# Swapping the walk order of the input products of a GRU and two LSTMs: batch innermost instead of time innermost

### What is the reference?

```python
# block 0: a GRU conditions on cond_1024, then mamba, cond2 attention, experts
x = x + mamba2(gru(cond_1024, x, W_z, U_z, C_z, b_z, W_r, U_r, C_r, b_r, W, U, C, b), ...)
x = x + moe0(cond2_attention(x, cond_1024, ...), ...)
# block 1: an LSTM, attention; an LSTM, experts
x = x + attention(lstm(x, cond_1024, L1_cond_Wx, L1_cond_Wh, L1_cond_b), ...)
x = x + moe1(lstm(x, cond_1024, L1_cond2_Wx, L1_cond2_Wh, L1_cond2_b), ...)

def lstm(x, h0, Wx, Wh, b):
    xW = jnp.einsum('ntd,dg->tng', x, Wx) + b
    def step(carry, xw_t):
        prev_h, prev_c = carry
        i, f, o, g = jnp.split(xw_t + prev_h @ Wh, 4, axis=1)
        i, f, o, g = sigmoid(i), sigmoid(f), sigmoid(o), tanh(g)
        next_c = f * prev_c + i * g
        next_h = o * jnp.tanh(next_c)
        return ((next_h, next_c), next_h)
    _, hs = jax.lax.scan(step, (h0, zeros), xW)
```

### Which lines change?

The four input columns of each sequence are no longer read next to one another. The moving operand is now walked step by step, with the 32 sequences innermost (reads 512 bytes apart), and the output in PSUM is walked in the order in which it lies (32 neighbouring words for each step; for the LSTMs the four steps of three gates stand 96 words apart, as before). Before, the read was innermost over the steps (4 bytes apart in the LSTMs, 8 bytes apart in the GRU) and the write innermost over them too, 96 words apart for three gates of an LSTM and 32 words apart for the fourth and for the GRU. The same values go to the same places.

```diff
@@ def gru_inputs_pe(self, e, g, odd):
-        xq = self.X[:, :, 8 * g + odd:8 * g + 8:2]
+        xq = self.X[:, :, 8 * g + odd:8 * g + 8:2].rearrange("p b s -> p s b")
...
-            mm(e, P.rearrange("p s b -> p b s"), self.gw[:, w, :], xq, False, False)
+            mm(e, P, self.gw[:, w, :], xq, False, False)
@@ def lstm_inputs_pe(self, e, li, q):
-        xq = self.X[:, :, 4 * q:4 * q + 4]
+        xq = self.X[:, :, 4 * q:4 * q + 4].rearrange("p b s -> p s b")
...
         for g in range(4):
-            P = B3[:, :, g, :] if g < 3 else B1[:, :, 0, :]
-            mm(e, P.rearrange("p s b -> p b s"), self.lw[:, g, :], xq, False, False)
+            mm(e, B3[:, :, g, :] if g < 3 else B1[:, :, 0, :], self.lw[:, g, :], xq, False, False)
             yield
```

### What did one profiled run look like?

The page is one execution under the profiler, slowest core; times in us unless marked ns, Lnnn a source line. Parts: engine busy times, 40 slices in busy tenths (PEclk is TensorE's granted clock), DMA queues, the critical chain, the costliest instruction groups (busy, mean ns, idle before and its releaser), DMA issues.

```text
span 2470.8 us, 64609 instructions
## 1 busy us (share of the span) xinstructions
PE 2178.0 (88%) x26681; PEld 1489.0 (60%) x26681; DVE 1754.2 (71%) x4002; ACT 1087.5 (44%) x2881; POOL 455.9 (18%) x791
## 2 busy tenths in 40 slices
PE   7888898898869888887899999958888799999988
PEld 5555444444544545543687787845666578888765
DVE  3443698999657777766777877717878567777776
ACT  2333256666531111113555555444444455555544
POOL 2211000000004242341011111244331111111100
PEclk8999799999786888876999999958999589999999
DMA  2000000000100000002111111016442211111111
GB/s 56 4 4 3 0 1 1 1 1 1 35 15 2 3 2 3 3 2 88 47 38 35 40 35 36 22 42 118 93 95 41 60 36 48 40 37 38 40 48 30
DMA packets 76070, 76.83 MB, mean 31 GB/s; under 512 B 15768, under 2 KB 57072, under 8 KB 74192
## 3 DMA queue, kind: packets, MB, share of 16 engines
q1 hardware_dynamic: 71872, 70.21, 11.2%
q10 hardware_dynamic: 3904, 2.49, 0.3%
HBM read 60.19 MB, written 11.82 MB: 29 GB/s over the span
## 4 chain that ended last, share of the span: by engine, by line
PE 36%; DVE 10%; ACT 7%; issue 4%; DMA 1%; SPq 0%; POOL 0%; ACTq 0%; DVEq 0%; POOLq 0%
PE B L85 36%; DVE work L2035 3%; DVE work L107 2%; ACT hr L103 2%; ACT L103 1%; DVE work L2039 1%; ACT work L103 1%; ACT ltc L103 1%; ACT catt L103 1%; ACT lth L103 1%; DVE hr L2026 1%; DVE catt L2330 0%; DVE lh L107 0%; DVE lpq L107 0%; DVE lth L107 0%
## 5 line engine op out<-in xcount | busy, mean ns | idle before, releaser
L85 PE MATMUL B<-gr,wres 128*128 128x512 f32 x1248 | 356.2, 414 | 26.4 <-DVE work L107 12.6
L2080 POOL COPY G<-lh 128x32 f32<-128x32 f32 x256 | 148.2, 579 | 792.1 <-DVE lh L107 792.1
L103 ACT ACTIVATE work<-B 128x512 f32<-128x512 f32 (+5 forms) x460 | 234.4, 526 | 117.2 <-PE B L85 62.5
L85 PEld LDWEIGHTS B<-lh,lw 128*128 128x128 f32 (+1 forms) x3256 | 236.8, 171 | 73.4 <-DVE lh L107 59.5
L85 PE MATMUL B<-work 128*128 128x128 bf16 (+3 forms) x1408 | 261.9, 314 | 16.7 <-ACT work L103 7.0
L85 PEld LDWEIGHTS B<-gr,wres 128*128 128x128 f32 x1248 | 217.9, 190 | 94.5 <-DVE work L107 30.4
L85 PE MATMUL B<-lh,lw 128*128 128x32 f32 (+1 forms) x3256 | 239.3, 255 | 28.9 <-DVE lh L107 27.7
L103 ACT ACTIVATE hr<-work 128x512 fp32r<-128x512 f32 x272 | 177.7, 653 | 144.9 <-DVE work L107 84.4
L85 PEld LDWEIGHTS B<-work 128*128 128x128 bf16 (+2 forms) x1408 | 143.2, 128 | 138.5 <-issue 80.7
L2026 DVE TENSOR_TENSOR hr<-work,hr 128x512 fp32r<-128x512 f32 x272 | 186.6, 686 | 35.3 <-ACT hr L103 35.1
L103 ACT ACTIVATE lth<-B 128x96 f32<-128x96 f32 (+1 forms) x512 | 103.2, 227 | 237.0 <-PE B L85 237.0
(11 more groups left out here) (259 smaller groups left out, 3868.8 us busy)
## 6 DMA issues: line engine op xcount, KB each, us to landing
work<-wdr SPq DMA_DIRECT2D x128, 256.0 KB, 3.2
scr<-catt SPq DMA_DIRECT2D x144, 64.0 KB, 2.1
work<-scr SPq DMA_DIRECT2D x16, 384.0 KB
work<-scr SPq DMA_DIRECT2D x16, 192.0 KB
catt<-in_L_ffn_ew SPq DMA_DIRECT2D x24, 128.0 KB, 2.2
work<-scr SPq DMA_DIRECT2D x16, 128.0 KB
out<-work SPq DMA_DIRECT2D x32, 64.0 KB, 2.2
work<-in_x ACTq DMA_DIRECT2D x2, 512.0 KB, 5.3
```

What stands on the lines that cost most here:

```text
L85: return e.matmul(out, lhsT, rhs, start=start, stop=stop, skip_group_check=True)
L103: return e.activation(out, in_, func, bias=bias, scale=scale)
L2080: e.tensor_copy(self.G[:, :, t], self.lh[:, t % 4, :]).then_inc(*inc("l.pool", "h", li, t))
```

### What were the times without the change?

| what | value |
|---|---|
| time, median of 3 (lowest to highest) | 2472.54 us (2471.58 to 2472.95) |
| time of the profiled execution, and its span | 2472.54 us, 2470.8 us |
| PE busy | 2178.0 us, 88% of the span |
| PE, input products of the LSTMs (`B<-X,lw`) | 512 instructions, 131.6 us |
| PE, input products of the GRU (`B<-X,gw`) | 192 instructions, 47.6 us |
| PE on the chain that ended last | 36% of the span |
| PE busy from 1200 to 1650 us (first LSTM with experts) | 419.27 of 450 us, clock granted 0.94 |
| PE busy from 2070 to 2330 us (in the second LSTM with experts) | 254.86 of 260 us, clock granted 1.00 |
| PE busy from 21 to 235 us (GRU) | 187.23 of 214 us, clock granted 0.97 |

### What was predicted before the run?

The prediction let all depend on TensorE's time per input product: 49 us more in the LSTMs, 39 us of it reaching the end, nothing from the GRU. 2472.5 + 39 = 2512 us, range 2471 to 2530 us.

### Faster or slower?

Run time went up by 1.2%.

The changed kernel takes 2498.64 us (median of 4 executions, 2494.68 to 2512.55) against 2472.47 us before (median of 4, 2471.58 to 2472.95). The medians differ by 26.2 us, and the ratio after/before on record is 1.0124, 95% interval 1.009 to 1.0157, that is 22 to 39 us. It is not the ratio of these two medians, which is 1.0106: eight executions of the changed kernel are on record, 2494.68 to 2512.55 us with a median of 2500.66 us. The profiled execution took 2495.1 us, with a span of 2493.3 us against 2470.8 us.

What follows compares the result with a forecast made beforehand.

Steps and rivals of the forecast that it cites:

- That far reads cost TensorE time as they cost VectorE: Input products on TensorE: reads 512 bytes apart cost 0.75 ns more a column, 0.19 us more a product.
- The rival with the small price: Input products: moving reads cost only 0.07 ns more a column, under 5 us in all, near 2476 us; chance 0.36 (within 0.2%).
- That writes scattered over PSUM hold the products back: Input products: neighbouring writes give back 0.04 us a product, 8 us in all, 2464 us; chance 0.07 (faster).
- That the GRU absorbs its part: GRU: 96 products grow 0.19 us each inside a 0.62 us gap with 0.22 us used; nothing reaches the end.
- That 80% of the LSTM products' growth reaches the end: Two LSTMs: 256 products grow 49 us; TensorE makes about 80% of the chain, so 39 us reach the end.

### Why was the prediction right in direction and mechanism, and too high in size?

The change made the kernel slower by 26.2 us (2472.47 to 2498.64 us) because TensorE, which computes the input products of the two LSTMs, then finds no two successive float32 words of the moving operand `X` in the same 16 bytes of SBUF. At the full clock such a product takes about 0.42 us instead of 0.22 us. With the read of before and the write of the change the kernel took 2472.07 us; with the read of the change and the write of before, 2495.06 us. So the read is the cause, and the order of the writes into PSUM has no part in it that shows. With two neighbouring words read together and then a jump of about 512 bytes the kernel took 2470.89 us, and with words 16 bytes apart 2498.60 us; the unchanged kernel beside these runs took 2473.74 and 2474.05 us.

- **That far reads cost TensorE time as they cost VectorE: right, and nearly to the number.** The prediction took 0.75 ns more for each element from a VectorE subtraction that walks `G` the same way (1068 ns against 686 ns), which made 0.19 us for a product of two instructions with 128 columns. Where TensorE never waits, a step with one product grew from 3.20 to 3.40 us. That is 0.20 us over 256 columns, 0.8 ns more each; with the 0.86 ns of before a column takes 1.6 to 1.7 ns. That the two engines would pay alike was assumed, and no run shows why they do, so there is luck in how close the number came. The prediction also tied the price to 512 bytes, and 16 are enough.
- **The rival with the small price fell.** It read 0.93 ns a column from 32 weight loads of 32 columns that walk `G` 512 bytes apart, and so expected 2476 us. It had no weight load with neighbouring words to compare with. Sixteen such loads stand in the GRU of the kernel before, in the row below: they start 7 ns apart and last 0.11 us each, where the far ones start 23 ns apart on average and last about 0.22 us. Loads for different strips of 32 columns overlap in time, so 0.93 ns a column is not what one load takes. The far weight loads look slow too; the moving operands of the two groups differ (8 against 32 columns), and no run isolates the cost.

```profile
102.08 0.22 PEld L85 LDWEIGHTS B<-gq,gn 128*32 128x32 f32 x16
```

- **That writes scattered over PSUM hold the products back: wrong.** With only the write changed to neighbouring words, the products kept their median length of 327 ns and the time stayed at 2472.07 us.
- **That the GRU absorbs its part: right.** With the GRU products changed alone, they grew from a median of 377 to 397 ns and the kernel took 2472.96 us beside 2473.74 us for the unchanged one. From an input product to the next recurrent one 0.62 us pass before and after, as that one waits for `grh`, an operand that VectorE has to write first.
- **That 80% of the LSTM products' growth reaches the end: this is the step that failed.** 256 products at 0.19 us are 49 us, of which the prediction let 39 us through, from the share of TensorE on the chain in one stretch of 62 us of the first LSTM. The two LSTMs grew by 28.9 us. Where this growth stands can be counted on TensorE itself, from the start of the weight loads for the products with `lh` (the output of the step before) in one step to their start in the next. The traces before and after have 252 such distances. In 193 of them the granted clock was full in both. 116 of these hold an input product, and before the change no wait of the weight loads for another engine of over 0.1 us: they grew by 23.8 us together, 0.205 us each. 74 held such a wait, 0.73 us on average: they grew by 1.4 us together. The other 3 hold no input product and kept their length. In 46 distances the clock was 0.50 in both traces, and they grew by 0.0 us together: 41 of them hold such a wait, and the product grows little there (from its first instruction to its second 375 ns became 389 ns, against 192 and 267 ns at the full clock). The last 13, of mixed clock, grew by 2.8 us. So the growth passed whole where TensorE did not wait and nearly not at all where it did, and about half of the steps wait.

The waits are mostly for VectorE: 50 of the 54 us that they add up to in the 74 steps. These are timelines of one such step of the second LSTM, in which VectorE also does the routing, before and then after; `[0.30 <-DVE work L107]` means that the queue of weight loads stood still for 0.30 us until VectorE had written `work`.

```profile
2070.95 0.47 PE L85 MATMUL B<-X,lw 128*128 128x128 f32 x2
...
2071.14 0.53 PEld L85 LDWEIGHTS B<-gr,wres 128*128 128x128 f32 x3
...
2071.23 0.69 DVE L107 SCALAR_TENSOR_TENSOR work<-B,work 128x512 f32<-128x512 f32 x1
2071.84 0.17 DVE L117 TENSOR_REDUCE catt<-catt 128x4 f32<-128x32 f32 x1
...
2071.97 0.53 PEld L85 LDWEIGHTS B<-gr,wres 128*128 128x128 f32 x3 [0.30 <-DVE work L107]
...
2073.49 0.97 PEld L85 LDWEIGHTS B<-lh,lw 128*128 128x128 f32 x8 [0.29 <-DVE lh L107]
```

```profile
2084.15 0.67 PE L85 MATMUL B<-X,lw 128*128 128x128 f32 x2
2084.42 1.36 PEld L85 LDWEIGHTS B<-gr,wres 128*128 128x128 f32 x6
2084.43 0.69 DVE L107 SCALAR_TENSOR_TENSOR work<-B,work 128x512 f32<-128x512 f32 x1
...
2085.04 0.17 DVE L117 TENSOR_REDUCE catt<-catt 128x4 f32<-128x32 f32 x1
...
2086.69 0.97 PEld L85 LDWEIGHTS B<-lh,lw 128*128 128x128 f32 x8 [0.23 <-DVE lh L107]
```

Before, the weight loads waited 0.30 us for VectorE in the middle of the `gr` products, which belong to the experts. After, that wait is gone: the longer input product fills it, and the next step's `lh` weights still wait for VectorE's `lh`. From the input product to those `lh` loads 2.54 us pass in both. The chain that ended last gives such steps to TensorE all the same. This is its share from 2068 to 2080 us of the kernel before, where that step lies:

```profile
by line: PE B L85 96.2%; DVE work L107 5.8%; issue 0.4%
```

The records of products overlap and hide the short waits; the waits in front of the weight loads show them. The counts rest on matching steps of the two traces. The trace with the LSTM products changed alone gives the same against the kernel before: 116 steps without a wait grew by 23.6 us, and 68 with one by 1.3 us. No run took the other engines' work out of the steps that wait.

The executions of one kernel differ by up to 21 us (the unchanged one, 2462.97 to 2483.87 us) and stretches without any changed product differ too: the first LSTM's first output ends at 1223.0 us before and at 1214.1 us after, with granted clocks of 0.80 and 0.81 from 700 us on. This is why the two spans differ by 22.5 us where the two LSTMs differ by 28.9 us. The effect is read from the medians and from the two LSTMs, which lasted 860.4 to 862.8 us in all four kernels with the changed or the 16-byte read of the LSTM products, and 830.6 to 835.2 us in the four others.

### What carries over to other kernels?

When a float32 matmul's columns can be read in several orders, take one in which at least two successive words lie in the same 16 bytes of SBUF, and let the order in PSUM be what it may: pairs cost nothing here, single words nearly doubled the product. To size such a change, multiply the cost of one product only by the steps in which TensorE never waits at the full clock. Here the trace before alone gives 116 such steps of 252, and 116 times the forecast 0.19 us is 22 us, where the medians differ by 26.2 us. Look for the waits in front of the weight loads, not at the chain's share alone, and leave out stretches at the low clock.

### What did the runs show of the hardware?

- The price of a moving read of float32 depends on how many successive words lie in 16 bytes, not on how far the next ones are. Four to 16 bytes (LSTM before) and two to 16 bytes (pairs, 2470.89 us) took the same; one to 16 bytes costs the same at a distance of 16 bytes (2498.60 us) as at 512 bytes (2499.73 us, both with the LSTM products alone). The Trainium skill, page "SBUF — State Buffer", section "Door 1: The DMA port swizzle", says that SBUF has 16-byte cachelines and that at least two hits on a line are needed for full bandwidth. The traces agree: a product starts 223 ns before the next with four successive words to 16 bytes, 224 ns with two and 312 ns with one. Words 12 bytes apart and pairs that lie across a boundary of 16 bytes were not tried, so no run tells an aligned line from a mere distance of under 16 bytes.
- The price has the look of a fixed time for each word: 1.6 to 1.7 ns a column at the full clock, and little at the granted clock of 0.50, where the first instruction of a product starts 375 ns ahead of the second before and 389 ns after (medians; 192 and 267 ns at the full clock). No run tests what the limit is.
- Accumulating writes of 128 columns into PSUM took the same time with neighbouring words as with words 32 or 96 apart: the median was 327 ns in both with the near read, and 407 ns in both with the far read. The Trainium skill, page "PSUM — Partial Sum Buffer", section "Specifications (TRN2)", says that any non-contiguous access pattern slows matmuls significantly. For these float32 products the measurement says otherwise, and it decides (2472.07 us with neighbouring writes beside 2473.74 us with scattered ones).
